# Order of transfers and of query blocks around the score maxima of an adaLN attention kernel on eight cores

### Which function is being tuned?

```
mod = (_silu(L0_c) @ L0_wmod).reshape(L0_c.shape[0], 6, 1, -1)      # c (2, 1024), wmod (1024, 6144)
sa, ca, ga, sb, cb, gb = (mod[:, 0], ..., mod[:, 5])
h = _layernorm(x, axis=-1) * (1 + ca) + sa                          # x (2, 2048, 1024), float32
Q = apply_rope((h @ Wq).reshape(2, 2048, 32, 32))
K = apply_rope((h @ Wk).reshape(2, 2048, 8, 32))
V = (h @ Wv).reshape(2, 2048, 8, 32)
scores = jnp.einsum('bkgtd,bksd->bkgts', Qh, Kh) / jnp.sqrt(32.0)   # 8 key heads, 4 query heads on each
attn = jax.nn.softmax(jnp.where(causal, scores, -jnp.inf), axis=-1)
x = x + ga * (jnp.einsum('bkgts,bksd->bkgtd', attn, Vh) @ Wo)       # ga first kept away from zero
```

### What was edited?

In the attention, the transfers of the queries and keys of group g+2 are issued ahead of the late rows of group g instead of behind them. The queries of a group come in three transfers instead of twelve. The first query block is made inside chunk 3, behind its first block of values; the accumulators' banks are given out anew, and the raw parts 2 and 3 of Wq reuse the places of parts 0 and 1, so that `kst` and `qst` of group 0 can be loaded earlier. The shift rows of group 0 are sent behind the store of query block 5. From query block 1 on, the sum of the two rotation products is made by GpSimd. At the start, the first lead piece of wmod is loaded ahead of Wk and Wv, and the low part of Wv is made by VectorE instead of GpSimd. The diff, cut to its core:

```diff
+def chunk_units(n):
+
+    values = [("v", n, a) for a in range(TT)]
+    return [("k", n, m) for m in range(KVB)] + values[:1] + ([("q", CHUNKS, 0)] if n == CHUNKS - 1 else []) + values[1:]
+
+
+UNITS = [unit for n in range(CHUNKS) for unit in chunk_units(n)] + [("q", CHUNKS, m) for m in range(1, QB)]
...
+V_BANKS = (2, 3, 6, 7)
+ADDED_BY_DVE = CHUNKS * KVB
...
 def bank_of(u):
 
-    return (u - first_unit(CHUNKS)) % 4 if u >= first_unit(CHUNKS) else ACC_BANKS[u % len(ACC_BANKS)]
+    kind, _, m = UNITS[u]
+    return V_BANKS[m] if kind == "v" else m % 4
...
+    return next((b for b in range(u)[::-1] if bank_of(b) == bank_of(u)), None)
...
+SHIFT_FIRST = 5
...
-        stage_q = [at(a, f"stage_q{i}", [P, KB, M_PER_PIECE * P]) for i, a in enumerate((56, 64, 48, 72))]
+        stage_q = [at(a, f"stage_q{i}", [P, KB, M_PER_PIECE * P]) for i, a in enumerate((56, 64, 56, 64))]
...
-        HEADS_DMA, PARTS_DMA = 3 * G, 3
+        HEADS_DMA, PARTS_DMA = 3, 3
...
-                    if p == 2:
-                        sp.wait_ge(tp_done, LAST_TURN[3] + 1)
+                    if p >= 2:
+                        sp.wait_ge(wq_lo, M_PER_PIECE * (p - 1))
...
                 def load_q(g, landed):
                     for row, part in ((0, 0), (1, 0), (2, 1)):
-                        for h in range(G):
-                            head = (g * G + h) * D
-                            sp.dma_start(f32(qst[g % NST][row * D:(row + 1) * D, :, h * QU:(h + 1) * QU]),
-                                         QS[part, head:head + D, :].rearrange("d (u r) -> d u r", r=QU)).then_inc(landed, 16)
+                        sp.dma_start(f32(qst[g % NST][row * D:(row + 1) * D, :, :].rearrange("d u (h r) -> d u h r", h=G)),
+                                     QS[part, g * P:(g + 1) * P, :].rearrange("(h d) (u r) -> d u h r", h=G, r=QU)).then_inc(landed, 16)
...
+                load_lead(0)
                 sp.dma_start(wk_raw[:, :, :], rows(io["wk"])).then_inc(wk_in, 16)
                 sp.dma_start(wv_raw[:, :, :], rows(io["wv"])).then_inc(wv_in, 16)
-                load_lead(0)
...
-                    if n == 3:
-                        load_wq(2)
-                        load_wq(3)
-                    for _, i, m in rot_units(n):
-                        store(n, i, m)
+                    (_, i0, m0), (_, i1, m1) = rot_units(n)
+                    store(n, i0, m0)
                     load_rope(n + 1)
+                    store(n, i1, m1)
                 is_stored(CHUNKS * KVB - 2)
                 is_stored(CHUNKS * KVB - 1)
-
-                sp.wait_ge(wlo_done, 1 + M_PER_PIECE)
+                sp.wait_ge(tp_done, len(TURNS))
                 load_k(0, slice(0, T), first_k)
+                load_wq(2)
+                load_wq(3)
                 for _, i, m in rot_units(CHUNKS):
                     store(CHUNKS, i, m)
                     if m == 0:
                         is_stored(i)
-
-                        sp.wait_ge(wlo_done, 1 + 2 * M_PER_PIECE)
                         load_q(0, first_q)
                     if m == 1:
...
                     if m in (2, 3):
                         is_stored(i - 1)
                         load_q(m - 1, loaded[(m - 1) % NST])
+                    if m == SHIFT_FIRST:
+                        shift_rows(0)
 
                 for g in range(HKV):
-                    shift_rows(g)
-                    if g == 0:
+                    if g:
+                        shift_rows(g)
+                    else:
                         for i in (NROT - 2, NROT - 1):
                             is_stored(i)
                         sp.wait_ge(silu_out, 16)
                         sp.dma_start(silu_late[:, :], SILU[0:1, :].broadcast_to((P, C))).then_inc(silu_in, 16)
                         for j in range(LATE_BUFS):
                             load_late(j)
+                    if g and g + NST - 1 < HKV:
+
+                        sp.wait_ge(scores_ready, g * NS)
+                        load_q(g + NST - 1, loaded[(g + NST - 1) % NST])
+                        load_k(g + NST - 1, slice(0, T), loaded[(g + NST - 1) % NST])
                     for j in range(sum(LATE_IN[:g]), sum(LATE_IN[:g + 1])):
                         if j + LATE_BUFS < LATE:
                             load_late(j + LATE_BUFS)
...
-                    if g and g + NST - 1 < HKV:
-
-                        sp.wait_ge(scores_ready, g * NS)
-                        load_q(g + NST - 1, loaded[(g + NST - 1) % NST])
-                        load_k(g + NST - 1, slice(0, T), loaded[(g + NST - 1) % NST])
...
+                def add_parts(i):
+                    pool.wait_ge(parts_done, i - ADDED_BY_DVE)
+                    pool.wait_ge(rot_free, i + 1)
+                    pool.wait_ge(q_hi, i - 1)
+                    pool.wait_ge(q_lo, i)
+                    nc.gpsimd.tensor_tensor(q[:, i % 2, :], xcos[:, :], xsin[:, :], ALU.add).then_inc(q_done, 1)
...
-                weight_low(WV_SPLIT)
...
+                        low_rot(NROT - QB)
...
-                weight_low(WQ_SPLIT + QB // 2)
-                weight_low(WQ_SPLIT + QB // 2 + 1)
-                for _, i, m in rot_units(CHUNKS):
+                pool.wait_ge(tp_done, len(TURNS))
+                ones_rows(0)
+                for _, i, m in rot_units(CHUNKS)[1:]:
+                    if m in (1, 2):
+                        weight_low(WQ_SPLIT + QB // 2 + 2 * m - 2)
+                        weight_low(WQ_SPLIT + QB // 2 + 2 * m - 1)
+                    add_parts(i)
                     low_rot(i)
-                    if m == 0:
-
-                        pool.wait_ge(wlo_done, 1 + M_PER_PIECE)
-                        ones_rows(0)
-                        weight_low(WQ_SPLIT + QB // 2 + 2)
-                        weight_low(WQ_SPLIT + QB // 2 + 3)
...
+                    if i > ADDED_BY_DVE:
+                        nc.vector.tensor_tensor(xsin[:, :], swp[:, :], rope[:, 1, :], ALU.mult).then_inc(parts_done, 1)
+                        return
                     stepped(nc.vector.tensor_tensor(xsin[:, :], swp[:, :], rope[:, 1, :], ALU.mult))
...
+                modulation(0)
                 weight_low(WK_SPLIT)
-                modulation(0)
+                weight_low(WV_SPLIT)
...
-                for m in range(QB // 2):
-                    weight_low(WQ_SPLIT + m)
+                weight_low(WQ_SPLIT)
                 for u, i, _ in rot_units(3):
                     rotate(3, u, i)
+                weight_low(WQ_SPLIT + 1)
...
+                for u, i, m in rot_units(CHUNKS)[:EARLY_FROM]:
                     rotate(CHUNKS, u, i)
+                    if m == 0:
+                        weight_low(WQ_SPLIT + 2)
+                        weight_low(WQ_SPLIT + 3)
...
                         v_part(n, u, a, 0, KB)
+                        if n == CHUNKS - 1 and a == 0:
+                            rot_part(CHUNKS, rot_units(CHUNKS)[0][0], 0, 0, KB)
                         if n + 1 < CHUNKS and a:
                             for k in range(2 * a - 2, min(2 * a, KB - TURN_LATE)):
                                 turn(n + 1, k)
-                for u, _, m in rot_units(CHUNKS)[:EARLY_FROM]:
+                for u, _, m in rot_units(CHUNKS)[1:EARLY_FROM]:
```

More of the change, by code:

```diff
@@ L85 @@
 TURN_LATE = 3
+def chunk_units(n):
+    values = [("v", n, a) for a in range(TT)]
+    return [("k", n, m) for m in range(KVB)] + values[:1] + ([("q", CHUNKS, 0)] if n == CHUNKS - 1 else []) + values[1:]
+UNITS = [unit for n in range(CHUNKS) for unit in chunk_units(n)] + [("q", CHUNKS, m) for m in range(1, QB)]
+NUNIT = len(UNITS)
+NROT = CHUNKS * KVB + QB
+V_BANKS = (2, 3, 6, 7)
+ADDED_BY_DVE = CHUNKS * KVB
 def first_unit(n):
-    return n * (KVB + TT)
+    return UNITS.index(("k", n, 0) if n < CHUNKS else ("q", n, 1))
 def rot_units(n):
-    if n == CHUNKS:
-        return [(first_unit(CHUNKS) + m, CHUNKS * KVB + m, m) for m in range(QB)]
-    return [(first_unit(n) + m, n * KVB + m, m) for m in range(KVB)]
+    kind, blocks = ("q", QB) if n == CHUNKS else ("k", KVB)
+    return [(UNITS.index((kind, n, m)), n * KVB + m, m) for m in range(blocks)]
 def v_units(n):
-    return [(first_unit(n) + KVB + a, n * TT + a, a) for a in range(TT)]
-NROT = CHUNKS * KVB + QB
-NUNIT = first_unit(CHUNKS) + QB
+    return [(UNITS.index(("v", n, a)), n * TT + a, a) for a in range(TT)]
 UNIT_OF = {u: ("rot", i) for n in range(CHUNKS + 1) for u, i, _ in rot_units(n)}
 UNIT_OF.update({u: ("v", i) for n in range(CHUNKS) for u, i, _ in v_units(n)})
-ACC_BANKS = (0, 1, 2, 3, 6, 7)
 def bank_of(u):
-    return (u - first_unit(CHUNKS)) % 4 if u >= first_unit(CHUNKS) else ACC_BANKS[u % len(ACC_BANKS)]
+    kind, _, m = UNITS[u]
+    return V_BANKS[m] if kind == "v" else m % 4
 def unit_before(u):
-    if u >= first_unit(CHUNKS) + 4:
-        return u - 4
-    return u - len(ACC_BANKS)
+    return next((b for b in range(u)[::-1] if bank_of(b) == bank_of(u)), None)
 UNITS_PER_STEP = CH // P
@@ L378, in program @@
```

(32 more changed lines are left out.)

### What did one profiled run look like?

One profiled execution on the slowest core, in us unless ns is written; L12 is line 12 of the kernel. 1 busy time (PEld: TensorE's weight loads), 2 busy tenths in 40 slices (PEclk: granted clock), 3 DMA queues, 4 the chain that ended last, 5 costly groups with the idle time before them and its releaser, 6 DMA issues.

```text
span 804.0 us, 9935 instructions; the slowest of 8 cores (786.4 to 804.0 us)
## 1 busy us (share of the span) xinstructions
PE 651.0 (81%) x3884; PEld 409.7 (51%) x3884; DVE 482.6 (60%) x766; ACT 278.7 (35%) x513; POOL 295.3 (37%) x164
## 2 busy tenths in 40 slices
PE   2378999949968995685796698698699859997997
PEld 2367988936643542332342343353344325676876
DVE  5895851448748886386386258239369345356633
ACT  2246337300023453253243143234354423334220
POOL 1466448470113535145135124315435325361000
PEclk9989999979978998698688567657797879998999
DMA  8993256347241214214114203302500152460001
GB/s 250 337 270 144 86 151 183 114 112 172 75 151 59 81 45 118 48 51 115 47 53 104 54 1 109 77 1 79 105 2 27 2 126 99 133 217 30 27 27 53
DMA packets 83171, 79.07 MB, mean 98 GB/s; under 512 B 58354, under 2 KB 64882, under 8 KB 82356
## 3 DMA queue, kind: packets, MB, share of 16 engines
q1 hardware_dynamic: 83124, 78.44, 34.4%
HBM read 67.79 MB, written 10.50 MB: 97 GB/s over the span
## 4 chain that ended last, share of the span: by engine, by line
PE 57%; DVE 17%; DMA 11%; SPq 7%; POOL 4%; ACT 2%; issue 2%; DVEq 0%; ACTq 0%; POOLq 0%
PE ps L1484 10%; PE ps L1458 9%; PE ps L1498 8%; PE ps L1425 8%; PE ps L1644 7%; SPq L556 5%; DVE stage_l L1054 5%; PE ps L1441 4%; PE ps L1509 4%; DVE maxp L1168 4%; DMA kst<-k_scratch 3%; DMA stage_g<-in_wT 2%; DMA stage_g<-in_wo 2%; DMA stage<-in_wmodT 2%; DVE rden L1201 2%; PE ps L1532 2%
## 5 line engine op out<-in xcount | busy, mean ns | idle before, releaser
L1168 DVE TENSOR_REDUCE maxp<-ps 128x1 f32<-128x512 f32 (+2 forms) x320 | 181.7, 601 | 153.9 <-PE ps L1462 93.7
L986 ACT ACTIVATE probs<-ps 128x512 f32<-128x512 f32 (+1 forms) x320 | 165.0, 534 | 288.7 <-PE ps L1484 167.6
L812 POOL TENSOR_TENSOR probs<-probs,probs 128x1920 f32<-128x1920 f32 (+3 forms) x64 | 151.6, 2370 | 264.8 <-ACT probs L986 171.3
L1458 PE MATMUL ps<-kst,qst 96*128 96x512 f32 (+2 forms) x320 | 146.0, 474 | 85.1 <-DMA kst<-k_scratch 56.4
L1484 PE MATMUL ps<-qst,kst 98*128 98x512 f32 (+1 forms) x320 | 154.8, 490 | 12.8 <-DMA qst<-shift_row 8.8
L1458 PEld LDWEIGHTS ps<-kst,qst 96*128 96x128 f32 x320 | 75.2, 237 | 98.2 <-issue 57.0
L1484 PEld LDWEIGHTS ps<-qst,kst 98*128 98x128 f32 x320 | 70.8, 222 | 101.7 <-issue 55.2
L1498 PE MATMUL ps<-probs,v 128*32 128x512 f32 (+15 forms) x1024 | 99.7, 467 | 0.0
L1054 DVE CUSTOM_DVE_ANT_0 stage_l<-stage_l,silu_late 128x1024 f32<-128x1024 f32 x32 | 77.4, 2417 | 0.0
L713 POOL TENSOR_TENSOR hT<-hf,hT 128x512 fp32r<-128x512 f32 x32 | 48.1, 1512 | 36.5 <-ACT hT L858 36.2
L1532 PE MATMUL ps<-wo,ot 128*128 128x512 f32 x192 | 48.0, 406 | 9.2 <-DVE wo L1219 9.2
(11 more groups left out here) (124 smaller groups left out, 666.8 us busy)
## 6 DMA issues: line engine op xcount, KB each, us to landing
stage_l<-in_wmodT SPq DMA_DIRECT2D x32, 512.0 KB, 3.3
stage<-in_wmodT SPq DMA_DIRECT2D x8, 1024.0 KB, 21.0
kst<-k_scratch SPq DMA_DIRECT2D x24, 256.0 KB, 4.6
qst<-q_scratch SPq DMA_DIRECT2D x96, 64.0 KB, 2.9
xa<-in_x SPq DMA_DIRECT2D x4, 1024.0 KB, 7.7
k_scratch<-qhl SPq DMA_DIRECT2D x8, 512.0 KB, 3.1
stage_q<-in_wq SPq DMA_DIRECT2D x4, 1024.0 KB, 8.2
q_scratch<-qhl SPq DMA_DIRECT2D x8, 512.0 KB, 3.0
```

The source lines that it names most:

```text
L812: nc.gpsimd.tensor_tensor(both, both, probs[second % PB][:, 2 * j + 1:NT, :, :], ALU.add).then_inc(pair_added, 1)
L986: nc.scalar.activation(probs[tile % PB][:, u0:u1, :, :].rearrange("p u h r -> p (u h r)"), s_exp[:, n % 2, 0:(u1 - u0) * P], ACT.Exp, scal ...
L1168: nc.vector.tensor_reduce(maxp[:, g % 2, u, t0 // ROUND_TILES:t0 // ROUND_TILES + 1], s_max[:, r % RING_BUFS, 0:(t1 - t0) * P], AX.X, ALU. ...
L1458: ins = nc.tensor.matmul(s_max[:, r % RING_BUFS, 0:(t1 - t0) * P], qst[i][0:3 * D, u, :], kst[i][0:3 * D, t0 * P:t1 * P], start=True, stop ...
```

### How long did it take before?

| | before |
|---|---|
| time, median of 3 runs (lowest to highest) | 813.89 us (812.08 to 819.18) |
| the profiled execution's own time | 805.8 us |
| span of the core shown (core 5, the slowest of the profile) | 804.0 us |
| spans of the eight cores | 786.4 to 804.0 us |
| mean granted TensorE clock of that core | 0.862 |
| TensorE (PE) matmul busy | 651.0 us (81%) |
| VectorE (DVE) busy | 482.6 us (60%) |
| ScalarE (ACT) busy | 278.7 us (35%) |
| GpSimd (POOL) busy | 295.3 us (37%) |
| chain of waits that ended last, by engine | PE 57%, DVE 17%, DMA 11%, SyncE's queue (SPq) 7% |

### What happened to the run time?

The edit saved 12.4% of the run time.

The changed kernel takes 714.87 us (median of 4 runs, 708.47 to 745.42) against 812.99 us (4 runs) for the kernel before in the same comparison. The ratio is 0.876, with a 95% interval of 0.867 to 0.884.

A forecast was written before the change was run, and what follows sets the result against it. The prediction took the attention, where the change acts most, to be bound by the transfer queue, not an engine. It summed 813.9 - 56.4 - 15 - 15 + 3 = 730.5 us and predicted 730 us, range 706 to 757 us.

The forecast's parts named there:

- The waits for keys, minus 56.4 us: Attention: key and query transfers issued at the group's start land before they are needed, so all five TensorE waits go.
- The stretch ahead of the attention, minus 15 us: Before the attention: 10.2 us wait for first queries and most of 7.8 us for shift rows go, a little handed back.
- TensorE's clock, minus 15 us: Attention: the slow stretches at a granted clock of 0.50 that follow the waits go, saving 15 us.
- New waits, plus 3 us on VectorE: Attention: new waits on VectorE, well filled in the first half of each group, cost 3 us.
- The other side: Denser attention mostly at 0.50 clock, early query block delays chunk 3: about 825 us; chance of over 1% slower 0.01.

### Why was the prediction right?

The forecast was 730 us in a range of 706 to 757, and 714.87 us was measured. Its mechanism held, and it was 15 us too high. The main cause of the gain is the place of the key and query transfers in SyncE's queue. With that reordering alone the kernel took 730.5 us (ratio 0.899), and with only that part put back the changed kernel took 796.3 us (0.979) instead of 714.9 (0.876). The reordering took away the five waits for keys (56.4 us on the core shown) and, with them, 18 us of slow clock on the median core (the median of the eight cores' values) and about 30 us on the slowest.

**The waits for keys, minus 56.4 us: right.** The prediction read them from the transfer queue: it issued five late rows of wmod, each held by VectorE, before the queries and keys. It put the moment from which these could have been issued some 20 us earlier; that is the stretch in which the five late rows were issued (20.9 us). The queue stood still ahead of them too: with the reordering alone the queries follow the shift rows by 4.3 us, where before it was 39.4 us, so the lead is some 35 us. On the core shown all five waits went. Of all eight cores that core had the shortest ones; the others had 57.9 to 63.7 us, and none of the eight has one left.

The Trainium skill ("DMA: Bandwidth & Descriptors", "Anatomy of one DMA — SWDGE (gpsimd) path") says that any semaphore wait happens on the issuing sequencer before dispatch, not in the DMA engines. The trace agrees: of the transfers behind a waiting late row none was issued until 313.76 us.

**The stretch ahead of the attention, minus 15 us: right in size, in part by luck.** On the core shown the first product for maxima came 6.0 us earlier (172.6 instead of 178.6 us). From there to the first scores it took 9.3 us less (46.7 instead of 56.0), with the wait of 7.8 us for shift rows gone. With the reordering alone the median core stayed as before (first product at 179.6 us against 179.2, then 56.2 us in both), so both gains belong to the other parts. But the wait for the first queries, which the prediction took away whole, only fell from 10.2 to 4.7 us (median core: from 11.1 to 6.4). And the sums on GpSimd, which it expected to hand a little back, gained 3 us: with them on VectorE the second stretch took 49.1 to 50.4 us on the eight cores, in the changed kernel 45.3 to 46.8 us.

**TensorE's clock, minus 15 us: the term that was mis-sized.** On the core shown TensorE's busy time in the attention fell by 31.4 us for the same products, from 371.5 to 340.0 us, as the mean granted clock rose from 0.79 to 0.88. The runs tie this to the waits. TensorE's busy time over the whole kernel, in us:

| kernel | waits for keys | median of 8 cores | slowest core |
|---|---|---|---|
| before | yes | 636.9 | 651.0 |
| before, with three query transfers instead of twelve | yes | 637.5 | 656.7 |
| changed, with the key and query transfers put back behind the late rows | yes | 638.7 | 661.9 |
| before, with the reordering alone | no | 619.1 | 621.2 |
| changed | no | 618.4 | 619.0 |

The medians of the two groups lie well apart, though single cores meet (622.0 us with the waits, 625.0 us without). A kernel with the waits pays 18 to 20 us of clock on a median core and some 30 to 43 us on the core that ends last. The prediction did not work its 15 us out: it had one window at 0.50 and one stretch of 39.4 us without such a wait, and set no stretch behind a wait against it. In the changed kernel with the transfers put back, on its slowest core, the clock fell from 0.95 to 0.50 over the wait of 15.1 us and stood at 0.50 for 20 further us of full work.

The Trainium skill ("TensorE: Matmul & The Clock Gate", "HAM oscillation — how this bites in real kernels") tells of waits for DMA after which TensorE starts its next work throttled; by that rule a wait costs more than its length, and the trace agrees (0.50 for 20 us after that wait).

**New waits, plus 3 us on VectorE: too small, and in the wrong place.** The waits for VectorE's maxima did not grow (18.1 to 16.8 us). TensorE's wait for the first part of Wo did, from 9.2 to 19.6 us on the core shown and from 12.6 to 18.2 us on the median core. It follows the reordering: with that alone the median core waits 21 us, with it put back 11 us. VectorE, which makes this part of Wo, itself waits there for the transfer of Wo (20.4 us before, 24.7 us after, on the core shown). Two cores of the changed kernel show a wait for shift rows (11.9 and 2.3 us) and a shorter one for Wo (2.3 and 8.3 us). Why the transfer takes that long, and what would bring Wo earlier, was not tried.

The sum on the core shown is -56.4 - 15.3 - 31.4 + 10.4 + 1.9 = -90.8 us, for 91.5 us of span. With 31 us in place of 15 for the clock and 10 in place of 3 for new waits, the forecast's own sum, 730.5 us, becomes 721.5 us. The other 7 us are in none of these terms. The profiled execution before took 805.8 us, 8 us less than the median from which the forecast was counted down, which is about that much.

**What was feared did not happen.** The other side was a denser attention at the clock of 0.50 for most of its length. It runs at 0.88, higher than the 0.79 with the waits.

**The other parts.** Three query transfers for a group instead of twelve, with nothing else changed, gave 1% (805.2 us, 0.990): they and the key transfers behind them took 8.5 us to issue, against 9.3 us for twelve and the keys, and the waits for keys shrank by 7.3 us on the median core. The sums on GpSimd gained 3 us ahead of the attention; in the whole time that is within the noise (717.8 us, 0.884, with them on VectorE). The early first query block, the new places of Wq, the shift rows behind block 5 and the changed start were not run apart, so how they share the rest of the 15 us gained ahead of the attention is open.

### What carries over to other kernels?

Where one queue issues everything in program order, look at which wait stands ahead of each transfer, not only at which transfer is late: a prefetch whose buffer has long been free can be held by another stream's buffers. Put the transfers whose buffers come free first, and that are needed on the critical engine, ahead of those that another engine releases one by one. When a wait of TensorE is taken away, count the clock too: compare its busy time for the same products with and without the wait, on all cores, since the slowest core sets the time.

### What did the runs show of the hardware?

- After a wait of 15.1 us for keys the granted clock stood at 0.50, the 1.2 GHz level, for two windows of 10 us in which TensorE was busy throughout (changed kernel with the transfers put back behind the late rows). In the kernel before, one such stretch shows 0.50 in the windows 450 to 460 and 460 to 470 us as well. How long it lasted differed from wait to wait and from core to core: with the same program, TensorE's busy time ranged from 622.0 to 661.9 us over the eight cores of that kernel, and from 613.8 to 625.0 us in the changed kernel.
- Four times fewer transfers of the same bytes shortened the time to issue by little: 5.48 us for three of 256 KB against 7.78 us for twelve of 64 KB, and the next three key transfers rose from 1.52 to 2.97 us. Over the five groups both together took 8.1 to 9.9 us instead of 9.3 to 10.5 us; in the changed kernel, where they go out ahead of the late rows, 6.1 to 7.0 us.
